# Two chunks of the second image's convolutions move into the first image's weight chain; diagonals, a clear and filler matmuls move too

**Profile.** The page is one execution under the profiler, slowest core; times in us unless marked ns, Lnnn a source line. Parts: engine busy times, 40 slices in busy tenths (PEclk is TensorE's granted clock), DMA queues, the critical chain, the costliest instruction groups (busy, mean ns, idle before and its releaser), DMA issues.

```text
span 574.1 us, 7803 instructions; the slowest of 8 cores (571.2 to 574.1 us)
## 1 busy us (share of the span) xinstructions
PE 486.4 (85%) x2454; PEld 305.6 (53%) x2454; DVE 363.2 (63%) x815; ACT 346.9 (60%) x805; POOL 190.4 (33%) x404
## 2 busy tenths in 40 slices
PE   0499949999925798789999897999999999999990
PEld 0343314555514244457777674554676767877760
DVE  3402475798989688876766985454666666667504
ACT  1255501524431014998898985775998899999733
POOL 1000003666645068543652543031122343321000
PEclk9999968999966899899999998999999999999996
DMA  8766610514000000000000000000000002000003
GB/s 193 196 143 155 153 26 1 132 43 114 27 5 0 4 8 10 7 2 2 0 1 1 2 1 3 1 14 2 10 1 0 2 2 112 2 1 1 1 0 116
DMA packets 10405, 21.44 MB, mean 37 GB/s; under 512 B 3189, under 2 KB 5257, under 8 KB 10232
## 3 DMA queue, kind: packets, MB, share of 16 engines
q1 hardware_dynamic: 10360, 20.89, 14.1%
HBM read 5.27 MB, written 3.21 MB: 15 GB/s over the span
## 4 chain that ended last, share of the span: by engine, by line
PE 57%; ACT 15%; DVE 14%; issue 8%; SPq 3%; DMA 2%; POOL 1%; ACTq 0%; POOLq 0%; DVEq 0%
PE pair L1591 10%; PE pair L1602 8%; PE pair L1522 6%; PE pair L1575 6%; PE pair L1630 6%; ACT pair L993 5%; PE pair L1558 5%; PE pair L1559 4%; ACT S L997 3%; ACT sampled L971 3%; PE pair L1613 3%; PE pair L1494 2%; DVE S L1340 2%; DVE S L1330 2%; DMA x<-in_x 2%
## 5 line engine op out<-in xcount | busy, mean ns | idle before, releaser
L993 ACT ACTIVATE pair<-pair 121x560 f32<-121x560 f32 (+1 forms) x180 | 124.0, 689 | 35.2 <-PE pair L1630 34.9
L1330 DVE SCALAR_TENSOR_TENSOR S<-pair,S 121x280 f32<-121x280 f32 (+1 forms) x180 | 86.7, 482 | 74.2 <-ACT S L997 73.0
L1591 PE MATMUL pair<-S,gT 121*128 121x225 f32 (+3 forms) x416 | 132.0, 401 | 0.8 <-DVE S L1340 0.5
L1602 PE MATMUL pair<-sampled,def_w 128*128 128x280 f32 (+2 forms) x378 | 123.5, 415 | 0.7 <-ACT sampled L971 0.7
L1221 DVE SCALAR_TENSOR_TENSOR xp<-pair,gw,vp 128x448 f32<-128x448 f32 x119 | 78.3, 679 | 23.6 <-PE pair L1559 22.7
L971 ACT ACTIVATE sampled<-pair 128x225 f32<-128x225 f32 (+2 forms) x208 | 83.8, 404 | 15.4 <-PE pair L1591 14.3
L997 ACT ACTIVATE S<-pair 121x280 f32<-121x280 f32 (+1 forms) x180 | 78.7, 437 | 0.1
L1602 PEld LDWEIGHTS pair<-sampled,def_w 128*128 128x128 f32 x378 | 69.6, 190 | 13.8 <-issue 1.5
L1591 PEld LDWEIGHTS pair<-S,gT 121*128 121x128 f32 x416 | 67.6, 191 | 13.4 <-ACT sampled L971 3.4
L827 POOL TENSOR_TENSOR y_im<-y_im,xp 128x448 f32<-128x448 f32 x42 | 44.9, 1069 | 52.0 <-DVE xp L1227 47.4
L827 POOL TENSOR_TENSOR xp<-xp 128x448 f32<-128x448 f32 x42 | 45.4, 1081 | 39.6 <-DVE xp L1227 35.6
(11 more groups left out here) (155 smaller groups left out, 659.9 us busy)
## 6 DMA issues: line engine op xcount, KB each, us to landing
stage<-xp SPq DMA_DIRECT2D x48, 130.2 KB, 2.4
stage<-xp SPq DMA_DIRECT2D x72, 72.2 KB, 2.1
x<-in_x SPq DMA_DIRECT2D x2, 896.0 KB, 7.5
out<-d_im SPq DMA_DIRECT2D x1, 1568.0 KB, 5.2
x<-in_x SPq DMA_DIRECT2D x2, 672.0 KB, 9.2
out<-vp SPq DMA_DIRECT2D x3, 448.0 KB, 3.6
def_w<-in_def_w SPq DMA_DIRECT2D x1, 576.0 KB
sel<-in_sel SPq DMA_DIRECT2D x1, 429.6 KB
```

What stands on the lines that cost most here:

```text
L993: nc.scalar.activation(both, both, ACT.Abs).then_inc(ax_ready.sem, 1)
L1330: nc.vector.scalar_tensor_tensor(to, bank[2 * (q % 2) + 1][0:SRC, 0:columns(q // TAPS)], -1.0, to, ALU.add, ALU.mult).then_inc(p_ready.sem, 1)
L1591: mm(bank[BANKS["sample", i, k][0][0]][:, 0:nt * SIZE[b] * SIZE[j]], gT[:, j, :], s_of(i)[:, t0:t0 + nt, :, START[j]:START[j] + SIZE[j]], ...
L1602: last = mm(bank[BANKS["conv", i, p][0][0]][:, 0:n], def_w[:, t, :], samples_of(i)[:, t, at:at + n], start=t == 0, stop=t == TAPS - 1)
```

**Starting point.**

| what | value |
|---|---|
| time, median of 3 runs | 577.02 us (576.84 to 577.74) |
| the profiled execution: its time, its span | 575.89 us, 574.1 us |
| TensorE matmul busy | 486.4 us, 85% of the span |
| VectorE busy | 363.2 us, 63% |
| ScalarE busy | 346.9 us, 60% |
| GpSimd busy | 190.4 us, 33% |
| chain that ended last, by engine | PE 57%, ACT 15%, DVE 14%, issue 8% |

**Task.**

```python
def reference(x, ...):                       # x: 16 x 128 x 56 x 56, float32
    x = x + L0(gn(x))                        # CoT-like block with dynamic 3x3 weights
    x = x + L1(gn(x))                        # deformable 3x3 convolution, GN, relu
    return x

def L0(x):
    k = relu(bn(conv3x3(x, ke_w, groups=8)))             # "ke", "k"
    w = relu(bn(conv1x1(stack(x, k), em1_w, groups=2)))  # "em1", "h"
    w = gn(conv1x1(w, em2_w, groups=2) + em2_bias)       # "em2", "w_stats": 9 weights per pixel and channel group
    v = bn(conv1x1(x, c1_w, groups=2))                   # "c1", "v"
    y = relu(bn(sum over 9 taps t of w[t] * shifted(v, t)))   # "tap", "y_relu"
    a = softmax(fc(relu(bn(fc(mean(y + k))))))           # "gap", "hidden", "logits", "exp", "att"
    return y * a[0] + k * a[1]                           # "x1_sum"

def L1(x):
    offset = conv3x3(x, offset_w) + offset_b             # "off"
    out = deform_conv(x, offset, deform_w)               # "step"
    return relu(gn(out) * gn_gamma + gn_beta)
```

**Modification.** The first two chunks of image 1's part B (both `ke`, both `c1`, the first `em1` and its `h_low`) are placed between the links of image 0's weight chain. The rest of image 1's part B is dealt over the first six chunks of image 0's taps, and no longer over all seven. Image 1's three `diag` leave image 0's attention chain and come after image 0's x1 norm; `r_clear`, which clears the offsets' array on GpSimd, comes after the norm for both images and waits for it. The filler matmuls (`keep_clock`) between attention and the offsets change from 14, behind a wait for x1, and 5 to 30 without a wait and 18. All three `rows` and `weights` of image 1 run beside the offsets.

```diff
+BESIDE_OFF = 3
...
-    out += [("w_moments", 0), ("w_mean", 0), ("w_var", 0), ("w_scale", 0), ("diag", 0, 0), ("rows", 0, 0), ("diag", 0, 1)]
-    out += [("weights", 0, 0), ("rows", 0, 1), ("diag", 0, 2), ("weights", 0, 1), ("rows", 0, 2), ("weights", 0, 2)]
+    k = ke(1, 0) + ke(1, 1)
+    out += [("w_moments", 0), *k[0:4], ("w_mean", 0), ("w_var", 0), ("w_scale", 0), ("diag", 0, 0), *c1(1, 0), *k[4:6]]
+    out += [("rows", 0, 0), ("diag", 0, 1), ("weights", 0, 0), *k[6:8], ("rows", 0, 1), ("diag", 0, 2), ("weights", 0, 1)]
+    out += [*c1(1, 1), ("rows", 0, 2), ("weights", 0, 2), *em1(1, 0), ("h_low", 1, 0)]
...
-    for s in range(CHUNKS + 2):
-        conv, mixed = s < CHUNKS, 1 <= s <= CHUNKS
+    for s in range(2, CHUNKS + 2):
+        conv, mixed = s < CHUNKS, s <= CHUNKS
...
-        while rest and spent * CHUNKS * TAPS <= u * total:
+        while rest and spent * (CHUNKS - 1) * TAPS <= u * total:
...
-    out += [("logits", 0), ("exp", 0), ("diag", 1, 0), ("att", 0), ("keep_clock", 14, CHUNKS - 3), ("diag", 1, 1), ("diag", 1, 2)]
+    out += [("logits", 0), ("exp", 0), ("att", 0), ("keep_clock", 30)]
     out += [("x1_sum", 0, i) for i in range(CHUNKS + 2)]
-    out += [("x1_moments", 0), ("x1_mean", 0), ("keep_clock", 5), ("rows", 1, 0), ("x1_scale", 0), ("r_clear", 0)]
+    out += [("x1_moments", 0), ("x1_mean", 0), ("keep_clock", 18), ("x1_scale", 0)]
     out += [("x1_norm", 0, i) for i in range(NORM_PIECES)]
-    out += [("weights", 1, 0)]
+    out += [("r_clear", 0), ("diag", 1, 0), ("diag", 1, 1), ("diag", 1, 2)]
...
-        if u < 2:
-            out += [("rows", 1, u + 1), ("weights", 1, u + 1)]
+        if u < BESIDE_OFF:
+            out += [("rows", 1, u), ("weights", 1, u)]
...
-    at(done + 3, 4, ("x1_scale", 1), ("r_clear", 1))
+    at(done + 3, 4, ("x1_scale", 1))
     for i in range(NORM_PIECES):
         at(done + 3, 5, ("x1_norm", 1, i))
+    at(done + 3, 6, ("r_clear", 1))
...
             def clear_offsets(n):
-                pool.wait_ge(x1_moments_ready.sem, n + 1)
+                pool.wait_ge(xp1_ready.sem, xp1_ready.value(n + 1, 0))
...
-            def keep_clock(times, chunks=0):
-                if chunks:
-                    pe.wait_ge(x1_ready.sem, x1_ready.value(0, chunks))
+            def keep_clock(times):
                 for _ in range(times):
                     mm(bank[0][:, 0:C], pair_avg[:], pair_avg[:], start=True, stop=True)
```

More of the change, by code:

```diff
@@ L232, in work_order @@
         rest += c1(1, s) if conv else []
-        rest += [("em2", 1, s - 2)] if s >= 2 else []
+        rest += [("em2", 1, s - 2)]
     cost = {"ke": 4, "em1": 4, "c1": 2, "em2": 2}
@@ L263, in work_order @@
         out += [("off", 0, i, t)]
-        if u < 2:
-            out += [("rows", 1, u + 1), ("weights", 1, u + 1)]
-        else:
-            out += early[(u - 2) * len(early) // (steps - 2):(u - 1) * len(early) // (steps - 2)]
+        if u < BESIDE_OFF:
+            out += [("rows", 1, u), ("weights", 1, u)]
+        else:
+            beside_off = steps - BESIDE_OFF
+            out += early[(u - BESIDE_OFF) * len(early) // beside_off:(u + 1 - BESIDE_OFF) * len(early) // beside_off]
         if t == TAPS - 1:
```

**Predicted.** The prediction took TensorE to pace image 0's taps, and VectorE once work had moved out. It summed 10.5 us for chain and taps and 1.5 behind attention: 577.0 - 12.0 = 565.0 us, range 561.0 to 569.5.

**Effect.** Run time went down by 2.3%.

The changed kernel takes 563.93 us (median of 4 runs, 563.05 to 564.61), against 577.31 us for the kernel before in the same comparison. The ratio is 0.9766, with a 95% interval of 0.9749 to 0.9782: 13.4 us less.

A forecast was written before the change was run, and what follows sets the result against it.

The forecast's parts named there:

- Chain and taps: Image 0's weight chain and taps: moved TensorE work and a faster clock together save 10.5 us.
- the clock: Weight chain and first taps: TensorE kept busy stays at full clock, about 2 us more saved.
- the moved work: Six ke rows, two c1, one em1 leave image 0's taps and mostly fill the chain's waits: 8.3 us of TensorE.
- a loss to VectorE: Image 0's taps: VectorE has only 1.3 us of 10 to spare against the gain.
- VectorE sets the pace, and near-equal engines stall one another: Image 0's taps: once TensorE's share falls by an eighth, VectorE paces them and the engines stall each other.
- Behind attention: After image 0's attention: x1 sums 1 us, norm 1.5 us earlier, diagonals give back about 1 us; 1.5 us left.
- The strongest way to the other side: Image 0's chain: late staged rows of image 1 grow it beyond the taps' saving; about 580 us, slower 0.04.

The follow-up runs named there:

- the chain alone: Kernel before with only image 1's two part B chunks moved into image 0's weight chain and the rest dealt over six chunks of taps: 567.27 us, ratio 0.9821.

**Why the prediction was right, and where two of its terms were not.**

The forecast was 565.0 us, 12 us less, and the time is 563.9 us, 13.4 us less. The main cause was named: TensorE's work for image 1 was moved out of image 0's taps, where TensorE was busy for 10.0 of 10 us, into image 0's weight chain, where it was busy for 5.36 of 11 us. With this part alone the kernel took 567.27 us, 10.2 of the 13.4 us. Almost all the rest is a part that the forecast didn't count at all. That the sum still came out near is in part luck: its terms missed by 1 to 3 us each, in both directions.

- **Chain and taps, 10.5 us forecast, 10.2 us measured: the sum was near, its two terms were not.** The forecast gave the clock 2 us, and the moved work all of its 8.3 us at full clock. It then spoke of a loss to VectorE, but its 10.5 us is above the 10.3 us that the two terms make: that loss isn't in the sum. With fillers in the chain and nothing moved, the granted clock there rose from 0.57 to 1.00 and the kernel took 5.25 us less; by the traces of eight cores the last product of the taps came 4.0 us earlier. Each of the chain's three `rows` matmul pairs takes 0.9 us for 1.65, the first product starts 2.4 us earlier, and the taps between 86 and 90 us run at 1.00 for 0.50. The moved work brought the other 5.2 us by the last product, of 8.3 us moved. The Trainium skill (TensorE: Matmul & The Clock Gate, "Loop structure matters more than you think") says that the loop nest decides whether matmuls stay warm: back to back they do, and with a long DMA wait between them they go cold. The trace agrees in kind, with waits for VectorE in place of a DMA: 0.57 in a chain of short matmuls between waits, and 1.00 when the same chain has matmuls in its waits.
- **"VectorE sets the pace, and near-equal engines stall one another": this step failed.** By it VectorE would pace the taps once TensorE's share in them had fallen. But the chain of waits runs on TensorE until 134.9 us, for the first 47 of the 63 products, and leaving out 3.3 us of VectorE's statistics moved the last product by less than 0.1 us and left the time at 563.76 us. The 8.3 us came back only in part for another reason: the change deals the rest of image 1's part B over six chunks of taps. That keeps TensorE full until about 140 us and leaves the last dozen products to VectorE (9.94 of 10 us from 140 to 150 us, TensorE 7.47) and then to GpSimd's trailing sums. Dealt over seven, the kernel took 560.54 us, the last product came 7.4 us earlier than with fillers alone, and the sums that follow the taps began 3.7 us earlier than in the changed kernel. The last statistics can trail the taps, because GpSimd's sums of the last chunk trail them too. Which of VectorE and GpSimd sets the pace of those last products isn't shown.
- **Behind attention, 1.5 us forecast, about 0.4 measured.** The parts came as said: with the diagonals gone the x1 sums came 1.2 us earlier, and VectorE's half of the norm took 1.10 us for 3.21 with the clear no longer beside it. But ScalarE's half takes 1.70 us and sets the end; the fillers, begun at half clock, held TensorE until 180.3 us with the norm done at 177.5; and the nine diagonals beside the clear took 4.24 us, where nine take 1.9 us in image 0's weight chain. At the first deformable step the changed kernel is 0.4 us ahead of the one with the chain alone. With 6 filler pairs for 18 it was 0.6 us further ahead, and its 562.92 us can't be told from 563.93 by their intervals.
- **Image 1's clear: not counted, worth 3.0 us by the times and 3.6 by the trace.** The forecast told of the clear only beside image 0's norm. The same line moved for image 1, in the middle of the deformable steps. There a 0.30 us cut of VectorE stood ahead of the norm and was held for 2.29 us by GpSimd's 2.71 us clear; TensorE, whose order has the offsets next, waited 2.60 us for the norm and restarted at half clock. With the clear put back for image 1 alone the kernel took 566.95 us, and the stretch of the steps around it, 13.42 us in the changed kernel, was 17.05 us again, as it is in the kernel before (17.02).
- **The strongest way to the other side** (image 1's staged rows come late and hold up image 0's chain) didn't happen: the first product of the taps comes 12.94 us after the weight moments for 14.16. It is 1.2 us later than with fillers alone, where VectorE has no subtraction of image 1 (`h_low`) ahead of it.

The sum by runs: 10.2 us from the chain and 3.0 from image 1's clear are 13.2 of 13.4 us; the remaining 0.2 us is what the work behind image 0's attention is left with, by subtraction, and it is within the intervals.

**What to carry to other kernels.**

A serial chain of small operations that leaves the matmul engine waiting costs twice: once in its own waits, and once in the slow clock that the next dense stage starts with. Fill it with real work from the dense stage, and price the two effects apart with a run that has fillers only. When work has been taken out of a stage, deal what is left over the whole of it, if what then ends late is hidden beside other trailing work: packing it into six of seven chunks cost 3.4 us here. And when a line of a helper serves two images, look up both places: the clear of image 1, in the middle of the deformable steps, was worth 3.0 us, while all that was changed behind image 0's attention, its clear included, was worth about 0.4.

**What the runs showed of the hardware.**

An operation of GpSimd can hold a short one of VectorE for as long as it runs. The cut from SBUF to SBUF, 0.30 us alone, took 2.29 us beside a 2.71 us clear and 2.65 us in the changed kernel, and both times it ended 0.16 us after the clear. Half a norm of 1568 elements took 3.21 us beside the clear and 1.10 us without it. ScalarE's half, 1.70 us, was the same in both. Not every operation of VectorE is held: the one at 345.30 us in the kernel before, which reads a PSUM bank (`pair`) and one array, took its usual 0.44 us beside the clear. The sums of x1, which read two arrays, take 1.01 us while GpSimd adds and 0.66 us once it is done:

```profile
168.08 1.01 DVE L1275 SCALAR_TENSOR_TENSOR x<-d_im,att,x 128x448 f32<-128x448 f32 x1
...
171.02 0.66 DVE L1275 SCALAR_TENSOR_TENSOR x<-d_im,att,x 128x448 f32<-128x448 f32 x1
```

(the changed kernel's timeline, core 0; GpSimd's seven sums end at 170.1 us). The Trainium skill (GPSIMD Engine Reference, "8. Key points") says that GpSimd shares its SBUF interfaces with VectorE and contends with VectorE's instructions in a two-port mode or with two SBUF inputs. For the two-input sums the trace agrees; in which mode the one-input operations ran no run here shows. The trace adds the sizes: the one-input operations lost nearly all of the time that they shared with the clear, and the two-input sums took about half as long again.

The fillers begun after a wait ran at half clock at first: TensorE had waited 6.86 us, the clock was granted at 0.50 from 173.9 to 177.0 us, and the 36 of the changed kernel took 6.48 us, where 24 in the weight chain took 2.94 us with the clock at 1.00. With 12 of them the offsets began at half clock at 177.2 us, and step 0 still came 0.6 us earlier, not later.
